# Start of a six-sublayer decoder kernel: x and the first attention's weights loaded and split inside the attention, with the token sort beside them

### What is the reference?

```python
x = _layernorm(x + _L0_attn_ref(x, L0_attn_W_qkv, L0_attn_W_out), axis=-1)   # x: (4, 512, 512) float32
x = _layernorm(x + _L0_xattn_ref(x, ctx_2048, ctx_2048, L0_xattn_gamma), axis=-1)
x = _layernorm(x + _L0_ffn_ref(x, L0_ffn_w_gate, L0_ffn_w_up, L0_ffn_w_down), axis=-1)
x = _layernorm(x + _L1_attn_ref(x, ...), axis=-1)
x = _layernorm(x + _L1_xattn_ref(x, itok_BxS_13_99985, ctx_2048, ctx_2048, ctx_2048), axis=-1)
x = _layernorm(x + _L1_ffn_ref(x, ...), axis=-1)

# _L0_attn_ref: 16 heads of 32, causal
qkv = jnp.einsum('btd,ed->bte', x, W_qkv)
att = softmax(where(causal, q @ k.T / HEAD_DIM ** 0.5, -inf))
out = jnp.einsum('btd,ed->bte', att @ v, W_out)
```

### What was edited?

The three blocks ahead of the attention and its own fill block are gone; their work stands in the attention's programs, through hooks that `attention` calls at the start of each step and, for ScalarE and VectorE, between the second and third head of a step (`_middle`). The splits go in 32 pieces of 128 x 512 instead of twelve larger ones, through six slots: 12 pieces before the first product (8 of them awaited by it), the rest in steps 0, 1, 2, 3 and 5. The loads of x itself come in four parts, in steps 1 to 4. The sort's first part stands in step 0, its reload in step 1, its end in step 2. `Route` holds the same operations as `load_constants` did and is cut here.

```diff
-def load_constants(core, a):
...
+class Route:
...
+    def sync(self, sp, step):
+        core, a = self.core, self.a
+        if step == 0:
+            for dst, src in ((self.ids, a["tokens"]), (self.before_p, a["before_p"]), (self.before_c, a["before_c"]),
+                             (self.meta, a["meta"])):
+                sp.dma_start(dst[:], src).then_inc(self.ids_loaded, 16)
+        if step == 1:
+            sp.wait_ge(core.meta_scattered, 16 * NT)
...
+    def vector(self, dve, step):
...
+        if step == 0:
...
+        if step == 2:
+            meta_s, expert0, chosen = self.meta_s, self.expert0, core.chosen
+            dve.wait_ge(self.meta_loaded, 32)
...
+    def gpsimd(self, pool, step):
+        core, meta = self.core, self.meta
+        if step == 0:
+            pool.wait_ge(self.step, 13 + self.E)
+            for t in range(NT):
+                pool.indirect_dma_start(core.meta_dram, bass.IndirectOffsetOnAxis(ap=core.place[:, t:t + 1], axis=0),
+                                        meta[:, 2 * t:2 * t + 2], None).then_inc(core.meta_scattered, 16)
+            pool.wait_ge(core.meta_scattered, 16 * NT)
+
+class Startup:
+
+    WIDTH, SLOTS = 512, 6
+
+    def __init__(self, core, a, w, wo, route, masks, v, k_stack, scope):
+        self.core, self.a, self.route, self.masks, self.v, self.k_stack = core, a, route, masks, v, k_stack
+        C, xt, W = range(DC), (core.xt_hi, core.xt_lo), self.WIDTH
+        weight = lambda src, dst, n: [(src[c * P:(c + 1) * P, n * W:(n + 1) * W],
+                                       *(d[:, c * src.shape[1] + n * W:c * src.shape[1] + (n + 1) * W] for d in dst)) for c in C]
+        batch = lambda b: [(a["x_t"][c * P:(c + 1) * P, b * S:(b + 1) * S],
+                            *(d[:, c * TOK + b * S:c * TOK + (b + 1) * S] for d in xt)) for c in C]
+
+        bursts = [batch(0) + weight(a["l0_qkv_t"], w, 0) + weight(a["l0_qkv_t"], w, 2), weight(a["l0_qkv_t"], w, 1),
+                  batch(1), weight(a["l0_out_t"], wo, 0), batch(2), batch(3)]
+        self.pieces = sum(bursts, [])
+        ends = [sum(len(x) for x in bursts[:n + 1]) for n in range(len(bursts))]
+        self.GATES, self.VALUES = 2 * DC, ends[0]
+        self.at_start = range(0, ends[0])
+        self.at_middle = {step: range(ends[n], ends[n + 1]) for n, step in enumerate((0, 1, 2, 3, 5))}
+
+        self.needed = {1: ends[1], 2: ends[2], 4: ends[4], 6: ends[5]}
+        self.raw = [core.sbuf(scope, "raw", W, F32) for _ in range(self.SLOTS)]
+        self.loaded = [core.sem("raw_loaded") for _ in range(self.SLOTS)]
+        self.hi_done, self.lo_done, self.set, self.const_loaded, self.x_loaded = (
+            core.sem(n) for n in ("split_hi_done", "split_lo_done", "const_set", "const_loaded", "x_loaded"))
+
+    def load(self, sp, pieces):
+        for i in pieces:
+            if i >= self.SLOTS:
+                sp.wait_ge(self.lo_done, i - self.SLOTS + 1)
+            sp.dma_start(self.raw[i % self.SLOTS][:], self.pieces[i][0]).then_inc(self.loaded[i % self.SLOTS], 16)
+
+    def sync(self, sp, step):
+        core, a = self.core, self.a
+        self.route.sync(sp, step)
+        if step == 0:
+            self.load(sp, self.at_start)
+            for dst, src in ((core.ident, a["ident"]), (core.ident16, a["ident16"]),
+                             (self.masks[0], a["masks"][0]), (self.masks[1], a["masks"][1])):
+                sp.dma_start(dst[:], src).then_inc(self.const_loaded, 16)
+        if step in self.at_middle:
+            self.load(sp, self.at_middle[step])
+        if step in (1, 2, 3, 4):
+            rows = slice((step - 1) * S, step * S)
+            sp.dma_start(core.x[:, (step - 1) * TB * D:step * TB * D].rearrange("p (t d) -> p t d", t=TB),
+                         a["x"][rows, :].rearrange("(t p) d -> p t d", p=P)).then_inc(self.x_loaded, 16)
+
+    def split_hi(self, act, pieces):
+        for i in pieces:
+            act.wait_ge(self.loaded[i % self.SLOTS], 16 * (i // self.SLOTS + 1))
+            self.core.nc.scalar.copy(self.pieces[i][1], self.raw[i % self.SLOTS][:]).then_inc(self.hi_done, 1)
+
+    def split_lo(self, dve, pieces):
+        for i in pieces:
+            dve.wait_ge(self.hi_done, i + 1)
+            self.core.nc.vector.tensor_tensor(self.pieces[i][2], self.raw[i % self.SLOTS][:], self.pieces[i][1],
+                                              ALU.subtract).then_inc(self.lo_done, 1)
+
+    def scalar(self, act, step):
+        if step == 0:
+            self.split_hi(act, self.at_start)
+            act.wait_ge(self.set, 6)
+
+    def scalar_middle(self, act, step):
+        self.split_hi(act, self.at_middle.get(step, ()))
+
+    def vector(self, dve, step):
+        core, nc = self.core, self.core.nc
+        if step == 0:
+            nc.vector.memset(core.eps[:], EPS).then_inc(self.set, 1)
+            nc.vector.memset(core.magic[:], MAGIC).then_inc(self.set, 1)
+            for tile, value in zip(self.v, (1.0, 0.0)):
+                nc.vector.memset(tile[:], value).then_inc(self.set, 1)
+            for tile in self.k_stack:
+                nc.vector.memset(tile[96:98, :], 1.0).then_inc(self.set, 1)
+        self.route.vector(dve, step)
+        if step == 0:
+            dve.wait_ge(self.set, 6)
+            self.split_lo(dve, self.at_start)
+
+    def vector_middle(self, dve, step):
+        self.split_lo(dve, self.at_middle.get(step, ()))
+
+    def tensor(self, pe, step):
+        self.route.tensor(pe, step)
+        if step == 0:
+            pe.wait_ge(self.lo_done, self.GATES)
+        if step == 1:
+            pe.wait_ge(self.const_loaded, 64)
+            pe.wait_ge(self.set, 6)
+        if step in self.needed:
+            pe.wait_ge(self.lo_done, self.needed[step])
+
+    def hooks(self):
+        return dict(sync=self.sync, scalar=self.scalar, vector=self.vector, tensor=self.tensor, gpsimd=self.route.gpsimd,
+                    scalar_middle=self.scalar_middle, vector_middle=self.vector_middle)
 
...
-def attention(core, cfg, q_stacks, k_stacks, v_hi, v_lo, v_at, prepare, finish, scratch, mask=None, mask_t=None):
+def attention(core, cfg, q_stacks, k_stacks, v_hi, v_lo, v_at, prepare, finish, scratch, mask=None, mask_t=None,
+              extra={}):
...
+    aside = lambda name: extra.get(name, no_extra)
...
             for step in range(U + 2):
+                aside("scalar")(act, step)
...
                 if on(step - 3):
                     finish["scalar"](act, step - 3)
+                aside("scalar_middle")(act, step)
                 for j in range(2):
                     slot(step, 1, j)
...
             for step in range(U + 2):
+                aside("vector")(dve, step)
                 for j in range(2):
                     slot(step, 0, j)
                 if on(step - 3):
                     finish["vector"](dve, step - 3)
+                aside("vector_middle")(dve, step)
...
             for step in range(U + 2):
+                aside("sync")(sp, step)
                 m = step - 1
...
-def output_projection(core, cfg, wo, ot, bias=None):
+def output_projection(core, cfg, wo, ot, bias=None, loaded=None):
...
+        if loaded is not None:
+            dve.wait_ge(loaded, 16 * (b + 1))
...
         sb = lambda name, cols, dt, rows=P: core.sbuf(scope, name, cols, dt, rows)
         w = [sb("wqkv", DC * WC, F16) for _ in range(2)]
         wo = [sb("wout", DC * D, F16) for _ in range(2)]
-        split_from_dram(core, [(wqkv_t, w[0], w[1]), (wout_t, wo[0], wo[1])])
         cfg = Attention(2 * NB, [P] * TB, S, DH, DH ** -0.5, True, (96,), 96)
         HU = cfg.HU
         VT = HU * (DH + 1)
...
         part = [sb("qk_part", 4 * S, F16) for _ in range(2)]
         ot = [sb("ot", DC * S, F16) for _ in range(2)]
         masks = [sb("mask", P, F16) for _ in range(2)]
-        set_, mask_loaded = core.sem("ones_set"), core.sem("mask_loaded")
-        with nc.Block() as block:
-            @block.vector
-            def _(dve):
-                for tile, value in ((v_hi, 1.0), (v_lo, 0.0)):
-                    nc.vector.memset(tile[:], value).then_inc(set_, 1)
-                for b in range(2):
-                    nc.vector.memset(k_stack[b][96:98, :], 1.0).then_inc(set_, 1)
-                dve.wait_ge(set_, 4)
-
-            @block.sync
-            def _(sp):
-                for n in range(2):
-                    sp.dma_start(masks[n][:], mask_dram[n]).then_inc(mask_loaded, 16)
-                sp.wait_ge(mask_loaded, 32)
-
+        startup = Startup(core, a, w, wo, Route(core, a, scope), masks, (v_hi, v_lo), k_stack, scope)
         part_done, stored = core.sem("part_done"), core.sem("part_stored")
         load = stack_loads(core, cfg, [q_stack[0], q_stack[1]], k_stack, scratch_hi, scratch_lo, ((0, 0, S),))
 
...
 
             b, g = divmod(u, 2)
             pe.wait_ge(core.part_free, n + 1)
+            if j == 1 and u == 0 and isinstance(i, int) and i == 0:
```

(106 more changed lines are left out.)

### Where does the old version spend its time?

The page is one execution under the profiler, slowest core; times in us unless marked ns, Lnnn a source line. Parts: engine busy times, 40 slices in busy tenths (PEclk is TensorE's granted clock), DMA queues, the critical chain, the costliest instruction groups (busy, mean ns, idle before and its releaser), DMA issues. The chain is left out here.

```text
span 3189.7 us, 47310 instructions
## 1 busy us (share of the span) xinstructions
PE 2344.1 (73%) x16197; PEld 1217.4 (38%) x16197; DVE 1630.1 (51%) x2880; ACT 708.7 (22%) x1161; POOL 675.6 (21%) x343
## 2 busy tenths in 40 slices
PE   0688887118860797378888539369999999999995
PEld 0255555004540343234444327234444444444442
DVE  3355565457756776646656532535434354444423
ACT  2032233202322454302112222111111111111110
POOL 1033345104650000014444322011001010010102
PEclk9899997558985899699999669689999999999997
DMA  4121120343204000211111040210010100100001
GB/s 161 50 58 44 51 58 11 132 119 73 48 1 158 1 0 1 93 40 52 37 41 48 1 158 2 79 40 2 37 40 0 39 13 27 39 0 0 0 0 53
DMA packets 106239, 144.04 MB, mean 45 GB/s; under 512 B 28672, under 2 KB 75904, under 8 KB 103040
## 3 DMA queue, kind: packets, MB, share of 16 engines
q1 hardware_dynamic: 100736, 125.52, 12.7%
q0 software_dynamic: 5376, 16.80, 1.4%
HBM read 108.38 MB, written 33.57 MB: 45 GB/s over the span
## 5 line engine op out<-in xcount | busy, mean ns | idle before, releaser
L674 PE MATMUL bank<-xt_hi,w 128*128 x2048 | 632.4, 386 | 95.1 <-POOL w L1744 95.1
L639 POOL TENSOR_TENSOR p_lo<-p_exp,p_hi 128x1280 f16<-128x1280 f32 (+2 forms) x160 | 432.9, 2706 | 722.7 <-DVE p_hi L559 722.7
L674 PE MATMUL bank<-xt_lo,w 128*128 x1024 | 395.1, 386 | 0.0
L1671 DVE SCALAR_TENSOR_TENSOR inner<-bank,gelu 128x512 f32<-128x512 f32 x128 | 88.5, 692 | 595.4 <-PE bank L674 595.4
L522 ACT ACTIVATE p_exp<-bank 128x512 f32<-128x512 f32 (+4 forms) x512 | 240.8, 516 | 543.8 <-PE bank L425 395.6
L1608 PE MATMUL bank<-w,inner_part 128*128 128x512 f16 x1536 | 342.0, 379 | 0.0
L674 PEld LDWEIGHTS bank<-xt_hi,w 128*128 128x128 f16 x2048 | 203.3, 99 | 348.0 <-issue 114.0
L1744 POOL TENSOR_TENSOR w<-code,s_lo 128x768 f16 x64 | 114.5, 1811 | 900.2 <-DVE w L1715 900.2
L578 DVE TENSOR_REDUCE top<-bank 128x1 f32<-128x512 f32 (+9 forms) x512 | 265.4, 545 | 60.9 <-PE bank L459 46.5
L1638 ACT ACTIVATE gelu<-bank 128x512 f32<-128x512 f32 x128 | 76.5, 597 | 691.9 <-PE bank L674 691.8
L1608 PEld LDWEIGHTS bank<-w,inner_part 128*128 128x128 f16 x1536 | 150.3, 98 | 181.2
(11 more groups left out here) (211 smaller groups left out, 4032.0 us busy)
## 6 DMA issues: line engine op xcount, KB each, us to landing
qk_parts_hi<-qk_part SPq DMA_DIRECT2D x32, 256.0 KB, 2.3
qk_parts_lo<-qk_part SPq DMA_DIRECT2D x32, 256.0 KB, 2.5
q_stack<-qk_parts_hi SPq DMA_DIRECT2D x64, 128.0 KB, 2.3
raw<-in_ctx_t SPq DMA_DIRECT2D x8, 1024.0 KB, 6.0
x<-in_x SPq DMA_DIRECT2D x1, 4096.0 KB, 15.0
raw<-in_x_t SPq DMA_DIRECT2D x4, 1024.0 KB, 5.9
k_stack<-qk_parts_hi SPq DMA_DIRECT2D x32, 128.0 KB, 3.0
q_stack<-qk_parts_lo SPq DMA_DIRECT2D x32, 128.0 KB, 2.5
```

What stands on the lines that cost most here:

```text
L639: nc.gpsimd.tensor_tensor(p_lo[j][0:kmax, :], p_exp[j][0:kmax, :], p_hi[j][0:kmax, :], ALU.subtract).then_inc(lo_done, 1)
L674: last = nc.tensor.matmul(out, lhs(a, c), rhs(b, c), start=(c == 0 and n == 0), stop=(c == chunks - 1 and n == 2 and not more))
L1671: nc.vector.scalar_tensor_tensor(inner[n % 2][:], core.psum[2 * (n % 2) + 1][:], H_SCALE / W_SCALE, gelu[n % 2][:], ALU.mult, ALU.mult).th ...
```

### What were the times without the change?

| What | us |
|---|---|
| median of 3 runs (3187.95 to 3195.96) | 3190.66 |
| the profiled execution's own time | 3191.85 |
| its span in the profile | 3189.7 |
| TensorE busy | 2344.1 (73%) |
| VectorE busy | 1630.1 (51%) |
| ScalarE busy | 708.7 (22%) |
| GpSimd busy | 675.6 (21%) |

### What was expected?

Serial programs before the first product would overlap, with VectorE's order setting it at 23 us: 3190.7 - 68 gained + 17 given back (16 in four steps, 1 in step 0) = 3140 us; likeliest 3139, range 3126 to 3152.

### What happened to the run time?

The edit saved 1.6% of the run time.

| | before | changed |
|---|---|---|
| median of 4 runs, us | 3189.65 (3187.95 to 3195.96) | 3138.51 (3130.77 to 3144.31) |
| ratio to before, 95% interval | | 0.9835 [0.9818, 0.9853] |
| profiled execution, its span, us | 3191.85, 3189.7 | 3144.31, 3142.3 |
| TensorE / VectorE / ScalarE busy, us | 2344.1 / 1630.1 / 708.7 | 2352.8 / 1635.2 / 711.6 |

The change makes the kernel faster by 51.1 us in the medians. The profiled execution of the changed kernel is the slowest of its four, and there the gain is 47.4 us in the spans.

What follows compares the result with a forecast made beforehand.

Steps and rivals of the forecast that it cites:

- First product at 23 us, set by VectorE's order: Kernel start: VectorE's fills, sort operations and eight small splits, in order, set the first product; 23 us, 68 us gained.
- The scatter runs beside step 0, with no cost in the sum: First attention: the sort's scatter runs beside step 0, which takes some 30 us; the sum has no term for it.
- Step 0 gives back 1 us: Step 0 of the first attention: splits and copies standing in program order hide behind a product; 1 us lost.
- 4 us on each of steps 1, 2, 3 and 5, for splits whose loads are issued late: Later steps: loads issued after the previous step's last stack load delay the next product's split; 4 us each, 16 us.
- The sum: Whole kernel: 3190.7 us, less 68 at the first product, plus 17 given back in the steps, is 3140 us.
- The way to end slower, a stop of 14 us or more in each of the five steps that split pieces: In-order waits for loads behind x's 1 MB pieces hold back the attention, 5 x 14.5 = 72 us, about 3195; chance 0.01.

### Why was the prediction right in its time, and where its steps were not?

The time came out at 3138.5 us, 3139 was forecast, in a range of 3126 to 3152. The gain is that serial stages now lie beside each other: the first product starts at 22.98 us instead of 90.82. The kernel keeps 51.1 of these 67.8 us. In the profiled execution 14.1 us are given back inside the attention, most of it where engines wait in program order, in steps 0 and 1, for pieces whose loads are late.

- **First product at 23 us, set by VectorE's order: right.** It came at 22.98 us. With only the 8.7 us of key fills moved from VectorE to GpSimd it came at 14.14.
- **The scatter runs beside step 0, with no cost in the sum: wrong.** With the sort alone put back ahead, the first product came 35.4 us later but the first normalisation only 29.2 us later, and the kernel took 0.9909 of the time before instead of 0.9835. So the sort beside the attention costs some 6 us, good to some 3, as the same steps differ by that much between executions. Beside the scatters the last of the twelve pieces of step 0 came too late, and the reload of the sorted list stood ahead of the pieces of step 1. With the reload behind them TensorE's longest stop there fell from 6.1 to 3.2 us, but the time from the second store of parts to the first normalisation stayed at 465.0 us, so that what the reload costs beyond step 1 is not shown.
- **Step 0 gives back 1 us: too small.** It gave back 4.1 us. The splits do hide behind a product; what was overlooked is the last of the twelve first pieces, which waits for a free slot and landed when the first product had already ended. TensorE idled 2.7 us instead of 1.4, and its matmuls then ran at the 1.2 GHz level (granted clock 0.50; 0.42 us for 256 columns instead of 0.27) for about seven us. It took six slots and the scatters together: with eight slots instead of six the stretch to the first store of parts took 15.2 us instead of 19.7, with six slots and the sort ahead 14.6, and before the change 15.6. With the same code in step 0, the kernel with the reload behind the pieces took 17.0 us, 1.4 more than before: the 4.1 us are those of one execution.
- **4 us on each of steps 1, 2, 3 and 5, for splits whose loads are issued late: the right mechanism, too large and too even.** They gave back 6.3, 0.4, 0.0 and 3.0 us, 9.7 and not 16. With the loads issued one step earlier and eight slots, the first product to the end of step 5 took 275.6 us, where the kernel before took 276.9 and the changed one 290.6, with every split still in its step. So most of the cost was the wait and not the work. The work shows too: inside the attention TensorE waited 22.2 us for score maxima in that kernel, 17.2 before the change and 17.2 with all pieces split ahead; a higher granted clock in steps 1 to 5 (0.95 instead of 0.92 before) made up for it. The sizes of single steps vary: step 2, with the same pieces, took 46.1 us in the changed kernel and 47.5 to 48.7 in four variants of it that load and split there too. Why step 3 charges nothing for ScalarE's wait of 3.0 us, and step 5 charges 3.0 us for one of 1.8, is open.
- **The sum: right partly because misses cancel.** 17 us of give-back were forecast; up to the first normalisation it was 14.1, 4.1 in step 0 where 1 was forecast and 9.7 in the four steps where 16 were. The rest isn't the attention's. In the profiled execution another 6.4 us are lost behind it: 7.9 us in two sublayers that the change doesn't touch, less 1.5 us gained elsewhere. The forecast had no term for that. A median within 1 us of the forecast is luck, as the four runs of the changed kernel alone spread over 13.5 us. Windows of the kernel before, cross attention and rotary attention (start and end, length, busy times with counts, granted clock as the third number from the end):

```profile
575.75:952.71 376.96, 205.10 (x2120) 114.56 (x2120) 231.76 (x325) 94.50 (x144) 142.24 (x48) 0.76 0.29 79
1270.27:1822.87 552.60, 398.51 (x3120) 214.52 (x3120) 318.51 (x641) 112.89 (x184) 178.33 (x96) 0.85 0.15 45
```

and of the changed kernel:

```profile
521.97:903.70 381.73, 208.97 (x2120) 117.60 (x2120) 232.73 (x325) 94.62 (x144) 142.25 (x48) 0.74 0.28 78
1219.87:1775.58 555.71, 402.31 (x3120) 215.70 (x3120) 318.85 (x641) 112.86 (x183) 178.43 (x96) 0.83 0.15 45
```

The same matmuls, 4.8 and 3.1 us longer at a lower granted clock. Over the eight kernels traced these two stretches took 377.0 to 381.8 and 546.1 to 556.1 us, with code that no edit touched. In the first of them all seven kernels with the new start took longer than the kernel before (379.1 us or more), so chance alone is not shown there; in the second they lie on both sides of it. The "TensorE: Matmul & The Clock Gate" page of the Trainium skill (Part 1, the clock gate) says that the throttled state is the default and that activity releases it. The trace agrees, with the half-speed matmuls behind the 2.7 us of idling in step 0. That moving a stage in time also shifts where its clock falls fits these stretches; no run isolates it.

- **The way to end slower, a stop of 14 us or more in each of the five steps that split pieces: did not come.** The largest loss of a step was 6.3 us.

### What carries over to other kernels?

Work moved from a serial start into a pipelined loop comes cheap only if its data is already there: issue its loads a step ahead of the program order that consumes them, with slots enough that the issue does not wait. Here that was worth 15.0 us from the first product to the end of step 5 (275.6 us instead of 290.6), 11.6 us up to the first normalisation, and in the whole kernel a ratio of 0.9795 to the kernel before instead of 0.9835. Look for the engine whose program order sets the first start, and take from it what another idle engine can do: the 8.7 us of fills moved the first product by 8.8 us and the first normalisation by 7.0, though the kernel's ratio only from 0.9835 to 0.9818, which its runs can't separate.

### What did the runs show of the hardware?

The issue of the first scatter on GpSimd stretched where it began inside an unbroken run of splits on VectorE. POOL's timeline of the kernel before, of the changed one (where the splits follow without a gap until 21.2 us) and of the one with loads a step early and eight slots (until 23.6 us), first scatter each:

```profile
6.89 1.11 POOL L179 DMA_INDIRECT sorted_meta<-meta,place  x1 [6.42 <-DVE split_tile L150]
```

```profile
17.85 4.30 POOL L181 DMA_INDIRECT sorted_meta<-meta,place  x1 [17.39 <-DVE split_tile L147]
```

```profile
17.85 6.71 POOL L181 DMA_INDIRECT sorted_meta<-meta,place  x1 [17.39 <-DVE split_tile L147]
```

It ends, 22.2 and 24.6 us, about 1 us behind the unbroken run of splits, which read two operands from the on-chip memory. The "GPSIMD Engine Reference" page of the Trainium skill (section 1, Specifications) says that GpSimd's interfaces to that memory are shared with VectorE and contended by instructions with two inputs there; these rows agree. Later scatters beside shorter runs of splits did not stretch like that: the changed kernel's fourth, at 25.32 us beside 1.39 us of splits, took 0.95 us.

A transfer of many single elements also held its issuing engine: the reload of 2048 elements of 4 bytes took 1.26 us of SyncE's time in the kernel before, 2.10 us ahead of the pieces and 7.83 us behind them and 1 MB of x. And a fill of two partitions with 4096 elements each took 3.47 us on VectorE, more than the 2.70 us that a fill of 3168 elements took on all 128: 0.85 us per thousand elements of a row in both, so the row's length counts, not the number of partitions.
